# Two buffers for the value weights, and GpSimd's power for the reciprocal deviations, in a decoder layer

## The chip, the cores and the metric

The kernel runs on one core of a Trainium2 chip. The metric is the device time of one execution in microseconds (us), lower is better. Engines are named as in the profile: PE (TensorE matmuls), PEld (its weight loads), DVE (VectorE), ACT (ScalarE), POOL (GpSimd), SP (SyncE, which issues most of the DMAs). Every engine works through its own instructions in order; engines wait for each other by semaphores.

## What is computed

One decoder layer on x of 4 batches, 256 tokens, width 256, with three residual blocks, each followed by a layer norm without scale and shift:

```python
x = _layernorm(x + attention(x))             # 16 heads of 128: RMS norm of q and k, rope, softcap 50, causal softmax
x = _layernorm(x + ssm(ctx_1024, gate=x))    # selective scan: 256 channels x 16 states, gated by silu(x)
x = _layernorm(x + ffn(x))                   # 8 experts, the best 2 of each token weighted by their softmax
# _layernorm: (x - mean) / sqrt(var + 1e-5)
```

## The kernel before

**Stages.** After a prologue of some 47 us the attention runs by 4 groups of 4 heads (`i`) and, inside a group, by 4 batches (`u`, 0 to 3). One pass is a *unit*, written by a function `unit` on each of PE, ACT, DVE and POOL; U = 4i + u. Each unit also carries four steps (j) of the state scan, so that one group covers four of the 16 states. I call the units of a group the first to the fourth. Then come the 8 experts, two token halves each, and the last layer norm.

**Full precision by halves.** A matmul of weights and activations is done in three passes on a high and a low half in fp32r. ACT or DVE casts a raw fp32 tile into the high half (`split_high`, line 832; `expert_high`, 1071), and POOL subtracts that from the raw tile for the low half (`split_low`, 1370; `low_expert`, 1421; `low_x2`, 1415). While group i runs, the weights of group i+1 are split. Those of k and q (`wkq`) have two buffers by the group's parity; those of v (`wv`) have one. So v's cast waits at the end of the third unit until the fourth batch's values are projected (line 1103), and POOL's two low halves stand in the fourth unit, where PE projects the first values of the next group.

**PE in a unit.** `scores` and `values` by head, and between them projections for the next units (`fill`), transposes of k, q and o (`turn_k`, `turn_q`, `turn_o`), the spreading of the scan's inputs (`spread`, 338), and `project_out` (354). `values` waits for POOL's causal mask (`mask`, 1356).

**POOL in a unit.** Masks 0 to 3 on the exponentials, four sums of the scan's products (`sum_y`, 1362), `norm_factors` (1343: one power, exponent -0.5, over the squares' sums), `scale_q` (1348), and the low halves of weights. The order is written out in `unit` (1425).

**DVE in a unit.** For each scan step `scan_in`, `scan`, `scan_out`; for each head `invert_z` and `norm_o` (the normed output o_s); `squares_of` for the next units' norms (ss); `low_o`, `add_y`.

**The last group.** There the first two layer norms run beside the attention. x1 of a batch (`make_x1`, 994) is normed a unit later; ACT's `gate` makes silu of it, POOL's `gate_y` (1409) multiplies it into the scan's sum, PE turns that (`turn_gated`, 368), and x2 (`make_x2`, 999) adds, norms, is turned (`turn_x2`) and split for the experts. `layer_norm` (967) is a generator of steps on DVE for the two 128-token tiles of a batch: statistics, aggregate, variance plus epsilon (lx), a chain of 11 instructions on 128x2 numbers for the reciprocal deviation (a shift and a subtraction from a constant on the bits, then three Newton steps of three instructions; `chain_steps`, 854), and the apply, a `tensor_scalar` per tile. `beside(early)` puts one step of each running norm between the other DVE instructions.

```python
for n, make in enumerate(steps):
    if n:
        dve.wait_ge(s, at + n)
    make().then_inc(s, 1)
    yield
```

**The tail.** After the last expert, norms of the four batches run on DVE in turn (`mix`, 1082), and SP stores each batch.

Of the kernel before, what the change touches and what calls it, by code (L numbers as in the profile page):

```python
# [16 lines left out]
I32 = mybir.dt.int32  # L17
# [18 lines left out]
MAGIC = float(0x5F3759DF)  # L36
# [8 lines left out]
NEWTON = 3  # L45
CHAIN = 3 + 3 * NEWTON


def build(nc, xT, x, wkqv, woT, qw, kw, cosT, sinT, ctxT, in_projT, channels, x_projT,
          dt_projT, gate, experts, out):  # L50
    with ExitStack() as ctx:
# [22 lines left out]
        wv = sb("wv", [P, 2, KD * GW], F32R)  # L74
# [40 lines left out]
        lt = sb("lt", [P, B * NT])  # L115
# [12 lines left out]
        h_odd = sb("h_odd", [P, 2, KM, 512], F32R)  # L128
# [8 lines left out]
        wv_hl = wv[:, :, :].rearrange("p h (k n) -> p h k n", k=KD)  # L137
# [7 lines left out]
        h_hl = [xd_hl[:, :, :].rearrange("p h (m n) -> p h m n", m=KM), h_odd[:, :, :, :]]  # L145
# [46 lines left out]
        def w_hl(i, part):  # L192
            return wv_hl if part == V else wkq_hl[:, i % 2, :, part]
# [612 lines left out]
        def _(dve):  # L806
# [47 lines left out]
            def chain_steps(x, y, t, first, final, s, at):  # L854

                steps = [first]
                steps.append(lambda: dve.tensor_scalar(t.bitcast(I32), x.bitcast(I32), 1, None, ALU.logical_shift_right))
                steps.append(lambda: dve.tensor_scalar(y.bitcast(I32), t.bitcast(I32), -1.0, MAGIC, ALU.mult, ALU.add))  # L860
                for k in range(NEWTON):
                    dst = final if k == NEWTON - 1 else y
                    steps.append(lambda: dve.tensor_tensor(t, y, y, ALU.mult))
                    steps.append(lambda: dve.scalar_tensor_tensor(out=t, in0=t, scalar=-0.5, in1=x, op0=ALU.mult, op1=ALU.mult))
                    steps.append(lambda dst=dst: dve.scalar_tensor_tensor(out=dst, in0=t, scalar=1.5, in1=y, op0=ALU.add, op1=ALU.mult))
                for n, make in enumerate(steps):
                    if n:
                        dve.wait_ge(s, at + n)
                    make().then_inc(s, 1)
                    yield  # L870

            def run(steps, n=CHAIN):
                for _ in range(n):
                    next(steps, None)
# [92 lines left out]
            def layer_norm(buf, b, s_step, at, s_done):  # L967
# [14 lines left out]
                def first():  # L982
                    dve.wait_ge(s_step, at + 2)
                    return dve.tensor_scalar(lx[:, n], mv[:, n, 1], LN_EPS, None, ALU.add)
# [345 lines left out]
        def _(pool):  # L1330
# [94 lines left out]
            def unit(i, u, more, splits, ending=False):  # L1425
# [3 lines left out]
                if splits and u == B - 1:  # L1429
                    split_low(i + 1, V, 0)  # L1430
# [90 lines left out]
```

## Time and profile before

| | |
|---|---|
| median of 3 runs | 567.82 us (566.55 to 568.03) |
| the profiled execution | 567.15 us |
| its span, from the first to the last instruction | 565.4 us |
| busy: PE, PEld, DVE, ACT, POOL | 504.1, 434.7, 451.0, 359.7, 321.5 us |
| mean granted clock of TensorE | 0.953 |
| chain that ended last | PE 54%, DVE 18%, POOL 14%, ACT 6%, issue 5% |

Busy time is an average over stages that differ: a wait costs only where the waiting engine sets the pace of its stage. So the profile is read here by stretches, and in a stretch by what ended the waits of the engine that sets the pace. A row of a timeline gives start, duration, engine, line, operation, output<-input, shape and count, and in brackets the idle time ahead of it with the instruction that ended it. In a timeline "x2" joins neighbouring instructions of one kind.

### The profile page before, as it was taken

To read this page: it belongs to the slowest core of one execution; us is meant where nothing else is said; L and a number is where in the kernel's file an instruction comes from. 1 tells how busy PE (TensorE), PEld (TensorE's weight loads), DVE (VectorE), ACT (ScalarE), POOL (GpSimd) and SP (SyncE) were. 2 spreads that over 40 slices of the span, in tenths; PEclk is the share of its full clock that TensorE was granted. 3 is DMA by queue.
4 is the path that set the end of the run, shared out by engine and by line. 5 is a ranking of instruction groups with operands and counts; after the bars stand their busy time and mean duration, and the time that the engine had idled before them with its cause. 6 is when DMAs were issued, how large, how long until landed. Compare 5 with 4: busy or idle time off the path is not lost.

```text
span 565.4 us, 8583 instructions
## 1 busy us (share of the span) xinstructions
PE 504.1 (89%) x2992; PEld 434.7 (77%) x2992; DVE 451.0 (80%) x907; ACT 359.7 (64%) x794; POOL 321.5 (57%) x240
## 2 busy tenths in 40 slices
PE   4768999999999999999989997975589999999991
PEld 1446798888898878898978896764568888888881
DVE  2949889888889889889879899989899755654658
ACT  3897778877878877878877877864224532222220
POOL 2735987885987885987885973735430222022200
PEclk9897999999999999999999998976699999999997
DMA  9500011110011110010020000000110011110002
GB/s 280 184 1 1 0 38 39 39 38 1 0 39 38 39 38 1 1 38 1 2 90 24 0 2 1 0 2 1 56 57 2 8 60 46 56 57 1 0 1 75
DMA packets 16251, 19.17 MB, mean 34 GB/s; under 512 B 2248, under 2 KB 12624, under 8 KB 16208
## 3 DMA queue, kind: packets, MB, share of 16 engines
q1 hardware_dynamic: 15104, 16.00, 8.8%
q10 hardware_dynamic: 1104, 2.62, 1.2%
q8 instruction: 24, 0.39, 0.3%
q14 instruction: 19, 0.16, 0.1%
HBM read 17.57 MB, written 1.05 MB: 33 GB/s over the span
## 4 chain that ended last, share of the span: by engine, by line
PE 54%; DVE 18%; POOL 14%; ACT 6%; issue 5%; DMA 1%; DVEq 0%; SPq 0%; POOLq 0%; ACTq 0%
PE bank L248 13%; PE bank L250 13%; PE bank L249 13%; POOL rs L1346 5%; PE bank L306 4%; DVE hb L949 3%; PE bank L322 3%; POOL y_m L1368 3%; POOL qk L1354 2%; POOL pT L1359 2%; PE bank L333 2%; PE bank L345 2%; PE bank L323 2%; PE bank L335 1%; PE bank L334 1%
## 5 line engine op out<-in xcount | busy, mean ns | idle before, releaser
L1368 POOL TENSOR_TENSOR y_m<-y_m,hb 128x512 f32<-128x512 f32 x64 | 97.8, 1529 | 58.1 <-DVE hb L954 57.6
L949 DVE TENSOR_TENSOR_SCAN hb<-dA,hb 128x512 f32<-128x512 f32 x64 | 94.5, 1476 | 2.0
L1423 POOL TENSOR_TENSOR wkq<-wraw,wkq 128x1536 fp32r<-128x1536 f32 x8 | 28.0, 3499 | 84.0 <-DVE wkq L1074 84.0
L1359 POOL TENSOR_TENSOR pT<-pT,causal 128x256 f32<-128x256 f32 x64 | 57.0, 894 | 18.1 <-ACT pT L670 18.0
L678 ACT ACTIVATE dA<-delta,a_cur 128x255 f32<-128x255 f32 x128 | 59.5, 531 | 6.1 <-DVE a_cur L933 3.2
L772 ACT ACTIVATE dA<-bank 128x512 f32<-128x512 f32 x32 | 19.1, 598 | 67.9 <-PE bank L250 67.9
L248 PE MATMUL bank<-wkq,xhl 128*128 128x512 f32 x128 | 56.2, 439 | 4.5 <-POOL wkq L1373 4.2
L1346 POOL TENSOR_TENSOR rs<-ss,mhalf 128x16 f32<-128x16 f32 x16 | 49.3, 3084 | 16.1 <-DVE ss L852 16.0
L1238 DVE TENSOR_TENSOR qk<-dA,bank 128x512 f32<-128x512 f32 x32 | 22.0, 687 | 45.2 <-PE bank L250 45.2
L248 PE MATMUL bank<-xhl,wkq 128*128 128x512 f32 (+1 forms) x136 | 51.6, 380 | 2.9 <-POOL xhl L1419 1.8
L250 PE MATMUL bank<-wkq,xhl 128*128 128x512 f32 x128 | 51.5, 402 | 0.0
L249 PE MATMUL bank<-xhl,wkq 128*128 128x512 f32 (+1 forms) x136 | 51.3, 377 | 0.0
L250 PE MATMUL bank<-xhl,wkq 128*128 128x512 f32 (+1 forms) x136 | 51.2, 377 | 0.0
L249 PE MATMUL bank<-wkq,xhl 128*128 128x512 f32 x128 | 51.1, 399 | 0.0
L852 DVE TENSOR_REDUCE ss<-squares 128x4 f32<-128x516 f32 x64 | 43.5, 680 | 8.5 <-ACT squares L560 8.3
L663 ACT ACTIVATE pT<-bank,rs 128x256 f32<-128x256 f32 x64 | 30.1, 470 | 26.4 <-PE bank L323 26.4
L560 ACT ACTIVATE squares<-bank 128x512 f32<-128x512 f32 x64 | 38.1, 596 | 11.0 <-PE bank L250 10.3
L943 DVE TENSOR_TENSOR hb<-du,bank 128x512 f32<-128x512 f32 x64 | 43.6, 681 | 1.8 <-PE bank L345 1.8
L954 DVE TENSOR_TENSOR hb<-hb,bank 128x512 f32<-128x512 f32 x64 | 43.4, 679 | 0.8
L306 PE MATMUL bank<-ident,qk 128*128 128x128 f32 x256 | 36.6, 285 | 6.1 <-ACT kT L658 4.1
L248 PE MATMUL bank<-wo_hl,oT 128*128 128x256 f32 x128 | 38.4, 300 | 2.1 <-DVE oT L926 1.4
L658 ACT ACTIVATE kT<-bank,f_cur 128x128 f32<-128x128 f32 x128 | 34.7, 382 | 7.8 <-PE bank L306 7.8
(179 smaller groups left out, 1556.6 us busy)
## 6 DMA issues: line engine op xcount, KB each, us to landing
wraw<-in_experts SPq DMA_DIRECT2D x8, 768.0 KB, 4.8
wraw<-in_wkqv SPq DMA_DIRECT2D x9, 512.0 KB, 3.2
wo_raw<-in_woT SPq DMA_DIRECT2D x4, 512.0 KB, 4.8
wraw<-in_wkqv ACTq DMA_DIRECT2D x3, 512.0 KB, 8.8
y_acc<-in_x SPq DMA_DIRECT2D x1, 1024.0 KB, 8.6
out<-xn SPq DMA_DIRECT2D x4, 256.0 KB, 2.2
o_s<-in_xT ACTq DMA_DIRECT2D x1, 512.0 KB, 4.1
qT<-in_xT ACTq DMA_DIRECT2D x1, 512.0 KB, 5.8
```

Source lines behind the costliest of these rows:

```text
L248: pe.matmul(dst, s[HI], m[HI], start=n == 0, stop=False)
L249: pe.matmul(dst, s[HI], m[LO], start=False, stop=False)
L250: last = pe.matmul(dst, s[LO], m[HI], start=False, stop=n == len(pairs) - 1)
L306: last = pe.transpose(turn[n % 2][:, h * P:(h + 1) * P], src[:, h * DH:(h + 1) * DH], ident[:, :])
L678: last = act.activation(dA[:, j % 2, c, 1:T], delta[:, c, u * T + 1:(u + 1) * T], ACT.Exp, scale=a_cur[:, c, j:j + 1])
L852: dve.tensor_reduce(ss[:, par, x_, :], squares[:, x_ % 2], mybir.AxisListType.X, ALU.add).then_inc(s_squared, 1)
L943: dve.tensor_tensor(hb[:, j % 2], du[:, :, u * T:(u + 1) * T], bx(bc_bank[:, 0:T]), ALU.mult).then_inc(s_dbu, 1)
L949: dve.tensor_tensor_scan(h, dA[:, j % 2].rearrange("p c t -> p (c t)"), h, 0.0, ALU.mult, ALU.add).then_inc(s_scan, 1)
L954: dve.tensor_tensor(hb[:, j % 2], hb[:, j % 2], bx(bc_bank[:, T:2 * T]), ALU.mult).then_inc(s_bcfree, 1)
L1346: pool.tensor_tensor(rs[:, par], ss[:, par], mhalf[:, :, :], ALU.pow).then_inc(s_stat, 1)
L1359: pool.tensor_tensor(d, d, bcast(causal[:, :].rearrange("p (o t) -> p o t", o=1), [P, 2, P]), ALU.mult).then_inc(s_masked, 1)
L1368: pool.tensor_tensor(y, y, hb[:, j % 2], ALU.add).then_inc(s_ysum, 1)
```

## The change

The value weights get a second buffer by the group's parity; the tile `h_odd`, which held the hidden layer of odd expert slots, goes and lives in the even buffer. The cast of the next group's v moves from the end of the third unit to its first half and loses its wait. On POOL the two low halves of v move from the fourth unit to the third, and the second low half of q from the third to the second. Of the layer norms the chain of 11 DVE instructions goes; POOL raises lx to the power -0.5 in one instruction (`deviations`), for 12 norms (3 blocks, 4 batches). The generator keeps three steps for it: epsilon, and two in which DVE issues nothing.

```diff
-        wv = sb("wv", [P, 2, KD * GW], F32R)
+        wv = sb("wv", [P, 2, 2, KD * GW], F32R)
-        h_odd = sb("h_odd", [P, 2, KM, 512], F32R)
+        h_odd = wv[:, 0].rearrange("p h (m n) -> p h m n", m=KM)
-            return wv_hl if part == V else wkq_hl[:, i % 2, :, part]
+            return wv_hl[:, i % 2] if part == V else wkq_hl[:, i % 2, :, part]
...
 # DVE, layer_norm
-                def first():
-                    dve.wait_ge(s_step, at + 2)
-                    return dve.tensor_scalar(lx[:, n], mv[:, n, 1], LN_EPS, None, ALU.add)
-                yield from chain_steps(lx[:, n], ln_r[:, n], lt[:, n], first, ln_r[:, n], s_step, at + 2)
-                dve.wait_ge(s_step, at + 2 + CHAIN)
+                dve.wait_ge(s_step, at + 2)
+                dve.tensor_scalar(lx[:, n], mv[:, n, 1], LN_EPS, None, ALU.add).then_inc(s_step, 1)
+                yield
+                yield
+                yield
+                dve.wait_ge(s_step, at + 4)
...
 # DVE, unit
                     if splits and u == at:
-                        if part == V:
-                            dve.wait_ge(s_copied, (U + 1) * NF + NF)
                         split_high(i + 1, part)
...
                 weights(K, 0)
+                weights(V, 2)
                 ahead(3)
...
-                weights(V, 2)
                 ahead(1)
...
 # POOL
+            def deviations(b, s_step, at):
+                n = slice(NT * b, NT * (b + 1))
+                pool.wait_ge(s_step, at + 3)
+                pool.tensor_tensor(ln_r[:, n], lx[:, n], mhalf[:, 0, 0:NT], ALU.pow).then_inc(s_step, 1)
...
 # POOL, unit
                 mask(U, 1)
-                if splits and u == B - 1:
-                    split_low(i + 1, V, 0)
+                if ending and u >= 2:
+                    deviations(u - 2, s_b[u - 2], 1)
+                if ending and u >= 1:
+                    deviations(u - 1, s_a[u - 1], 0)
                 sum_y(U, u, 0)
-                if splits and u == B - 1:
-                    split_low(i + 1, V, 1)
...
                 if splits and u == 2:
-                    split_low(i + 1, Q, 1)
+                    split_low(i + 1, V, 0)
                 sum_y(U, u, 1)
...
                 if splits and u == 1:
                     split_low(i + 1, Q, 0)
+                    split_low(i + 1, Q, 1)
+                if splits and u == 2:
+                    split_low(i + 1, V, 1)
...
                 if ending and u == 3:
+                    deviations(3, s_a[3], 0)
                     low_x2(1)
...
 # POOL, after the last unit
+            deviations(2, s_b[2], 1)
             low_expert(1, 1)
             low_x2(2)
+            deviations(3, s_b[3], 1)
             for i in range(1, E // 2):
                 for p in range(2):
                     low_expert(i * 2 + p, p)
+            for b in range(B):
+                deviations(b, s_c[b], 0)
```

Line numbers of the changed kernel are some 20 lower. On POOL, from the splits of the third unit to the last mask of the fourth, before (1373 is a split, 1368 a sum, 1359 a mask, 1346 the norm factors' power):

```order
L1373 TENSOR_TENSOR wkq<-wraw,wkq 128x512
L1368 TENSOR_TENSOR y_m<-y_m,hb 128x2x256 x3
L1359 TENSOR_TENSOR pT<-pT,causal 128x2x128 x2
L1373 TENSOR_TENSOR wv<-wraw,wv 128x512
L1368 TENSOR_TENSOR y_m<-y_m,hb 128x2x256
L1373 TENSOR_TENSOR wv<-wraw,wv 128x512
L1359 TENSOR_TENSOR pT<-pT,causal 128x2x128
L1346 TENSOR_TENSOR rs<-ss,mhalf 128x16
L1359 TENSOR_TENSOR pT<-pT,causal 128x2x128
```

The same stretch of POOL with the change (1350 is a split, 1345 a sum, 1336 a mask, 1323 the norm factors' power):

```order
L1350 TENSOR_TENSOR wv<-wraw,wv 128x512
L1345 TENSOR_TENSOR y_m<-y_m,hb 128x2x256
L1350 TENSOR_TENSOR wv<-wraw,wv 128x512
L1345 TENSOR_TENSOR y_m<-y_m,hb 128x2x256 x2
L1336 TENSOR_TENSOR pT<-pT,causal 128x2x128 x2
L1345 TENSOR_TENSOR y_m<-y_m,hb 128x2x256
L1336 TENSOR_TENSOR pT<-pT,causal 128x2x128
L1323 TENSOR_TENSOR rs<-ss,mhalf 128x16
L1336 TENSOR_TENSOR pT<-pT,causal 128x2x128
```

Both wv splits now stand in the third unit, on either side of the second sum, and nothing but a sum stands between the masks of the fourth. On POOL in the last group's fourth unit, from the sum behind the last mask, before (1419 is the low half of x2, 1423 that of an expert, 1413 the gate product):

```order
L1368 TENSOR_TENSOR y_m<-y_m,hb 128x2x256
L1419 TENSOR_TENSOR xhl<-u_s,xhl 128x2x256
L1423 TENSOR_TENSOR wkq<-wraw,wkq 128x1536
L1413 TENSOR_TENSOR du<-y_m,delta 128x2x256
L1368 TENSOR_TENSOR y_m<-y_m,hb 128x2x256
L1419 TENSOR_TENSOR xhl<-u_s,xhl 128x2x256
L1368 TENSOR_TENSOR y_m<-y_m,hb 128x2x256
L1423 TENSOR_TENSOR wkq<-wraw,wkq 128x1536
```

The same with the change (1390 is the new power; 1402, 1406 and 1396 are the low halves of x2 and of an expert and the gate product):

```order
L1345 TENSOR_TENSOR y_m<-y_m,hb 128x2x256
L1402 TENSOR_TENSOR xhl<-u_s,xhl 128x2x256
L1406 TENSOR_TENSOR wkq<-wraw,wkq 128x1536
L1396 TENSOR_TENSOR du<-y_m,delta 128x2x256
L1345 TENSOR_TENSOR y_m<-y_m,hb 128x2x256
L1390 TENSOR_TENSOR ln_r<-lx,mhalf 128x2
L1402 TENSOR_TENSOR xhl<-u_s,xhl 128x2x256
L1345 TENSOR_TENSOR y_m<-y_m,hb 128x2x256
L1390 TENSOR_TENSOR ln_r<-lx,mhalf 128x2
L1406 TENSOR_TENSOR wkq<-wraw,wkq 128x1536
```

The low half of x2 of batch 1 now stands behind the power of batch 3's first norm, and the second expert's low half behind the power of batch 2's second norm. On DVE in the same unit, from the second scan product to low_o, before (954 is the product, 865, 863 and 864 are Newton steps, 989 the apply, 959 invert_z, 964 norm_o, 926 low_o):

```order
L954 TENSOR_TENSOR hb<-hb,bank 128x512
L865 SCALAR_TENSOR_TENSOR ln_r<-lt,ln_r 128x2
L863 TENSOR_TENSOR lt<-ln_r 128x2
L989 TENSOR_SCALAR xn<-xn,mv,ln_r 128x256 x2
L864 SCALAR_TENSOR_TENSOR lt<-lt,lx 128x2
L959 RECIPROCAL rz<-bank 128x2
L865 SCALAR_TENSOR_TENSOR ln_r<-lt,ln_r 128x2
L964 TENSOR_TENSOR o_s<-bank,rz 128x2x128
L989 TENSOR_SCALAR y_acc<-y_acc,mv,ln_r 128x256 x2
L926 TENSOR_TENSOR oT<-bank,oT 128x4x128 x2
```

The same with the change (932, 937, 942 and 904 are the product, invert_z, norm_o and low_o, 1053 is the second expert's cast):

```order
L932 TENSOR_TENSOR hb<-hb,bank 128x512
L937 RECIPROCAL rz<-bank 128x2
L942 TENSOR_TENSOR o_s<-bank,rz 128x2x128
L904 TENSOR_TENSOR oT<-bank,oT 128x4x128 x2
L1053 CAST wkq<-wraw 128x1536
```

The Newton steps are gone, and both applies have moved ahead, to the places behind the first and the second invert_z of the unit.

## Rows read from the trace of the kernel before

**Rows 1.** Table by stretches: bounds, length, busy us (count) of each engine, clock, DMA.

```profile
114.36:137.14 22.78, 21.06 (x134) 18.06 (x133) 18.82 (x32) 17.04 (x42) 17.03 (x13) 1.00 0.07 24
...
178.49:198.78 20.29, 20.29 (x135) 18.24 (x133) 17.64 (x29) 17.18 (x42) 15.53 (x12) 1.00 0.07 27
...
283.21:305.98 22.77, 21.11 (x134) 18.08 (x133) 18.79 (x32) 17.05 (x42) 17.02 (x13) 1.00 0.22 70
...
326.73:353.29 26.56, 23.12 (x138) 20.05 (x137) 25.31 (x52) 20.59 (x45) 15.83 (x13) 0.94 0.00 1
353.29:379.39 26.10, 21.33 (x131) 18.93 (x130) 24.03 (x62) 19.72 (x43) 14.60 (x12) 0.87 0.00 1
379.39:410.42 31.03, 18.18 (x90) 15.83 (x89) 28.26 (x63) 11.49 (x24) 14.42 (x11) 0.67 0.08 26
...
440.00:554.00 114.00, 113.18 (x666) 100.36 (x664) 67.98 (x145) 34.48 (x58) 21.05 (x6) 1.00 0.09 28
```

**Rows 2.** Timeline of PE, fourth unit of the second group.

```profile
207.21 0.47 PE L248 MATMUL bank<-wv,xhl 128*128 128x512 f32 x1 [1.06 <-POOL wv L1373]
...
212.28 0.49 PE L333 MATMUL bank<-v_s,pT 128*128 128x129 f32 x2 [0.52 <-POOL pT L1359]
```

**Rows 3.** Timeline of POOL in the same unit.

```profile
205.80 1.26 POOL L1373 TENSOR_TENSOR wv<-wraw,wv 128x512 fp32r<-128x512 f32 x1
...
207.71 3.82 POOL L1346 TENSOR_TENSOR rs<-ss,mhalf 128x16 f32<-128x16 f32 x1
211.51 0.72 POOL L1359 TENSOR_TENSOR pT<-pT,causal 128x256 f32<-128x256 f32 x1
```

**Rows 4.** Timelines of ACT and PE, batches 1 and 2 of the last group.

```profile
342.88 1.06 ACT L652 ACTIVATE oT<-bank 128x512 fp32r<-128x512 f32 x2
...
348.46 0.70 PE L372 MATMUL bank<-ident,du 128*128 128x128 f32 x4 [2.17 <-POOL du L1413]
...
369.24 1.85 PE L306 MATMUL bank<-ident,o_s 128*128 128x128 f32 x8 [2.57 <-DVE o_s L964]
```

**Rows 5.** Timelines of POOL, DVE and PE, batch 3 of the last group.

```profile
394.88 3.46 POOL L1423 TENSOR_TENSOR wkq<-wraw,wkq 128x1536 fp32r<-128x1536 f32 x1
...
394.98 3.37 DVE L864 SCALAR_TENSOR_TENSOR lt<-lt,lx 128x2 f32<-128x2 f32 x1
...
398.95 1.97 PE L306 MATMUL bank<-ident,o_s 128*128 128x128 f32 x8 [5.19 <-DVE o_s L964]
```

**Rows 6.** Timeline of DVE, third unit of the second group.

```profile
184.96 0.69 DVE L852 TENSOR_REDUCE ss<-squares 128x4 f32<-128x516 f32 x1 [0.71 <-ACT squares L560]
...
198.63 0.69 DVE L835 CAST wv<-wraw 128x1024 fp32r<-128x1024 f32 x1
```

**Rows 7.** Timeline of POOL behind the first unit of the third group.

```profile
244.63 2.05 POOL L1359 TENSOR_TENSOR pT<-pT,causal 128x256 f32<-128x256 f32 x2 [0.40 <-ACT pT L670]
```

**Rows 8.** Timelines of POOL and DVE, batch 1 of the last group; a group by line.

```profile
334.25 2.91 POOL L1346 TENSOR_TENSOR rs<-ss,mhalf 128x16 f32<-128x16 f32 x1 [0.70 <-DVE ss L852]
...
335.63 1.23 DVE L949 TENSOR_TENSOR_SCAN hb<-dA,hb 128x512 f32<-128x512 f32 x1
...
L1404 POOL MEMSET pool_mark<- 128x1 f32 x1 | 0.1, 98 | 0.0
```

**Rows 9.** Timelines of POOL and PE at the entry of the experts.

```profile
409.11 1.26 POOL L1419 TENSOR_TENSOR xhl<-u_s,xhl 128x512 fp32r<-128x512 f32 x1 [1.09 <-ACT xhl L694]
...
410.42 0.50 PE L248 MATMUL bank<-xhl,wkq 128*128 128x512 f32 x1 [1.84 <-POOL xhl L1419]
...
418.91 0.47 PE L248 MATMUL bank<-xhl,wkq 128*128 128x512 f32 x1 [1.03 <-DVE qk L1238]
...
422.93 0.66 PE L380 MATMUL bank<-ident,xn 128*128 128x128 f32 x4 [1.05 <-DVE xn L989]
```

**Rows 10.** Timeline of DVE in the tail.

```profile
557.17 0.24 DVE L984 TENSOR_SCALAR lx<-mv 128x2 f32<-128x2 f32 x2
...
561.37 1.38 DVE L989 TENSOR_SCALAR xn<-xn,mv,ln_r 128x256 f32<-128x256 f32 x4
```

More of the change, by code:

```diff
@@ L35 @@
 SCORE_SCALE = DH ** 0.5 / CAP
-MAGIC = float(0x5F3759DF)
 HI, LO = 0, 1
@@ L44 @@
 K_TURN, O_TURN, Q_TURN, Y_TURN, TURNS, EVACS, FIRST = 0, 2, 4, 6, 7, 6, 4
-NEWTON = 3
-CHAIN = 3 + 3 * NEWTON
 def build(nc, xT, x, wkqv, woT, qw, kw, cosT, sinT, ctxT, in_projT, channels, x_projT,
@@ L114, in build @@
         lx = sb("lx", [P, B * NT])
-        lt = sb("lt", [P, B * NT])
         gl = sb("gl", [P, B * NT, E])
@@ L136, in build @@
         wkq_hl = wkq[:, :, :, :].rearrange("p s h (x k n) -> p s h x k n", x=2, k=KD)
-        wv_hl = wv[:, :, :].rearrange("p h (k n) -> p h k n", k=KD)
+        wv_hl = wv[:, :, :, :].rearrange("p s h (k n) -> p s h k n", k=KD)
         wf_raw = wraw[:, :].rearrange("p (s m k n) -> p s m k n", s=2, m=3, k=KD)
@@ L144, in build @@
         sg = dA[:, :, :, :].rearrange("p s c t -> p s (c t)")
-        h_hl = [xd_hl[:, :, :].rearrange("p h (m n) -> p h m n", m=KM), h_odd[:, :, :, :]]
+        h_odd = wv[:, 0].rearrange("p h (m n) -> p h m n", m=KM)
+        h_hl = [xd_hl[:, :, :].rearrange("p h (m n) -> p h m n", m=KM), h_odd]
         h32 = qk[:, :, :].rearrange("p (r m) n -> p r m n", r=2)
@@ L852, in squares_of, with run @@
                 dve.tensor_reduce(ss[:, par, x_, :], squares[:, x_ % 2], mybir.AxisListType.X, ALU.add).then_inc(s_squared, 1)
[L854 to L872, printed above, removed]
+            def run(steps, n):
                 for _ in range(n):
```

## The prediction

> **What bounds the kernel now.** I read the table by stretches first [rows 1]: one row for a unit (a head group with a batch), from the first score matmul of the unit to that of the next. In the third unit of a group PE is busy for all of its 20.29 us; in the fourth it has 22.78 and 22.77 us for the same matmuls, in the first and the last of three such units. In the last head group the units take 26.56, 26.10 and (up to the first expert matmul) 31.03 us; there DVE is busy 25.31, 24.03 and 28.26 us and PE only 18.18 of the last 31.03. The experts after 440 take 114.00 us with PE busy 113.18. So PE sets the pace in the first three groups but for the fourth unit, DVE with POOL in the last group, and PE again in the experts.
>
> Then the timeline of PE in one fourth unit [rows 2]: it waits 1.06 us for POOL's low half of wv and 0.52 us for the last mask. POOL shows why [rows 3]: the two wv splits stand ahead of the power for the norm factors, and the last mask comes behind that, at 211.51. Without those 2.5 us the mask comes that much sooner, and with it the turns that close the unit.
>
> In the last group I read who ended each PE wait [rows 4, 5]. In batch 1 PE waits 2.17 us for the gate product on POOL, in batch 2 2.57 us and in batch 3 5.19 us for o_s from DVE. In batch 3 DVE is full, and one Newton step of 128x2 takes 3.37 us: it begins just after POOL's expert split (394.88) and ends with it. This is the pattern to keep in mind: such a DVE instruction stands still while POOL works on a big tile.
>
> **The change, part by part.** All terms are against the profiled execution, 567.15 us (span 565.4), 0.67 below the median of 567.82.
>
> *The wv split, 7.0 us.* In unit 4 POOL loses two splits; the unit can fall to unit 3's 20.29 us, so 2.48 us is the most. I take 2.33, since unit 4 keeps its own f_cur and group columns; three units give 7.0 (5.0 to 7.4). The split's work goes elsewhere. DVE's cast (0.69) leaves the end of unit 3 and stands now ahead of a reduce that waits 0.71 us for ACT [rows 6]: free. POOL's first wv split takes the place of a q split, the second follows the second sum, and a q split goes to unit 2. Unit 1 has had that load (a split ahead of the second sum, two behind it), and POOL still waited 0.40 us for ACT after it [rows 7]: free. If that cover were gone, each of 9 moved instructions would cost up to 1.3 us. The raw loads on SP's queue wait for splits that are all earlier now; the first expert load comes about a unit sooner.
>
> *The power's price.* No row shows a power over two columns. Below stands POOL's smallest instruction, 0.098 us; above, the power over 16 columns, 2.91 us [rows 8]. POOL's time follows the columns: a 128x512 subtract takes 1.26 [rows 3], 128x1536 3.46 us [rows 5]. So (2.91 - 0.10) x 2/16 + 0.10 = 0.45 us, my estimate; it is the same operation, so I scale it rather than take the small row. Twelve of them replace 12 x 11 = 132 DVE instructions. Does a power stop DVE as the expert split does? In rows 8 a scan (two SBUF inputs) runs inside the 2.91 us power from 335.63 to 336.86 and is done before the power is, at 337.16: no.
>
> The Trainium skill says otherwise (SBUF — State Buffer, Who interferes with whom): a DVE instruction with two SBUF inputs and a GpSimd one that reads SBUF exclude each other for the whole instruction. The trace agrees for subtracts and sums, as the 3.37 us step shows, and not for the power. By that rule 12 powers would stop DVE for up to 12 x 0.45 = 5.4 us; by the row for nothing. I go by the row and keep the rule as a rival.
>
> *Batch 1 of the last group, 0.5 us (0 to 1).* The chain's steps leave DVE and o_s comes 0.7 us or more earlier, but ACT loads a table and makes the gate before it copies oT (342.88, rows 4), and that stays. low_o, the scan's last product, sum and gate product follow: PE's wait for the gate product ends about 0.5 us sooner. The new power sits on POOL ahead of sum 0; mask 2 and the norm factors stand behind it. POOL waits 0.70 us for ss ahead of the norm factors [rows 8], so 0.45 is hidden.
>
> *Batch 2, 0.6 us (-0.5 to 1.2).* o_s can be ready 2 us sooner, but ACT's table, gate and copies again allow only 1.0. Two powers stand ahead of sum 0, and x2's normalisation of batch 0 now falls beside that sum, which may hold it up to 1.2 us and the second value matmul behind it. I take off 0.4.
>
> *Batch 3 to the first expert, 4.7 us (3 to 5.4).* Before, o_s is done at about 398.8, 19.4 us into the unit. 22 steps leave DVE: the blocked one (3.4 us), and some 3.5 us of others. The applies of x2 and x1 come early and may be held for 1.3 us by POOL's sum, so o_s comes 5.3 to 6.8 us sooner. Part is lost again: POOL's expert split of 3.46 us now meets DVE's second expert cast, which waits for it and has the scan behind it; and on POOL the low half of x2 of batch 1 stands behind the power of x1 of batch 3. That power needs add, statistics, aggregate and epsilon first, while before the low half started at 409.11, at once after ACT's copy. PE waits for it at 410.42 [rows 9]. That costs 1.4 to 1.8 us, counted in. Going through queue by queue I get 4.3 to 5.4 us. A higher clock (0.67 granted on average in this stretch, between its levels of 1.2 and 2.4 GHz) is not counted.
>
> *Entry of the experts, 1.9 us (0.5 to 2.1).* PE waits 1.03 us for the first hidden product and 1.05 us for x2 of batch 2 [rows 9], both behind the chains on DVE. Now a power and one apply lead there. The expert split of slot 1 starts about 1.5 us later, behind a power, but ends ahead of PE's need.
>
> *Tail, 2.2 us (1 to 2.9).* From the epsilon of the last two batches (557.17) to the end of the last applies (562.75) it takes 5.6 us [rows 10]. Now the applies of batches 0 and 1 (1.39) move ahead of the aggregates: epsilon at about 558.45, hand over 0.1, two powers 0.9, the last apply 0.7 and its wait 0.1: 560.25. That is 2.5; for hand overs I take 2.2.
>
> Sum: 7.0 + 0.5 + 0.6 + 4.7 + 1.9 + 2.2 = 16.9 us. 567.15 - 16.9 = 550.25; with the 0.67 to the median, **551 us**.
>
> **Rivals.** *The power has a flat price (slower).* If two columns cost the 2.91 us of 16, POOL's queue is what everyone waits for. Of the 12 powers some 8.8 count: 0.8 in batch 1, 2 in batch 2, 3 in batch 3, 1 at the entry, 2 in the tail. Each costs 2.46 us more than I take: 21.6 - 16.9 = 4.7 us slower, 572.5. It decides from 0.45 + 16.9/8.8 = 2.4 us on. For it: the power's only row is some 176 ns a column, where subtracts show about 2, so nothing is known of how that time arises. Against: POOL's other rows go by columns. 4%.
>
> *The chain was not the bound.* In the last group the same waits may end on ACT's tables and POOL's sums, and batch 3 gives only the 0.5 us of batch 1. Then 7.0 + 0.5 + 0.6 + 0.5 + 0.5 + 2.2 = 11.3: 556.5. For it: batch 1, where ACT pins oT. Against: the 5.19 us wait on DVE. 14%.
>
> *The split only moves the stall.* POOL in units 2 and 3 gets so late that the wv term is nothing: 9.9 us remain, 558. Against: unit 1's row. 5%.
>
> *The power stops DVE.* By the mechanism of the 3.37 us step, were a power to act like a subtract, 8 of 12 on the path take 0.45 each: 3.6 us, 554.5. For it, that step; against, the scan. 10%. It is the case of the Trainium skill's rule above (SBUF — State Buffer, Who interferes with whom).
>
> **How the numbers follow.** My forecast has 67%. Its terms' good ends add up to about 20 us, so with the clock 546; the bad ends, of which not all fall together, and the second rival reach 557.5. That leaves out the first and third rivals and some 10% of misjudged terms: 546 to 557.5 holds 8 in 10. A change of under 0.3%, 1.7 us, can't be told from none. The first rival gives slower, 4%; a price of the power near 2.4 us, or several bad ends together, gives same, 3%; the rest is faster, 93%.
>
> **What would show it.** Fourth units of 20.3 to 20.6 us, with no PE wait for wv, and units 2 and 3 unchanged: right. Rows of a 128x2 power of 0.3 to 0.6 us: right; over 1 us: the flat price. DVE busy some 6 us less in batch 3, PE's 5.19 us wait for o_s below 1 us, the stretch up to the first expert near 26 us, low x2 right behind a power. Scans beside powers at 1.2 us: the row holds. The tail after the last matmul about 2 us shorter. I am wrong if batches 1 to 3 of the last group (83.69 us in rows 1) stay over 82 us with short powers.

## The result and the profile after

The changed kernel takes 552.99 us (median of 4 runs, 552.82 to 554.97) against 567.92 for the kernel before on the same chip: ratio 0.9754, 95% interval 0.9729 to 0.978. The forecast was 551 us, range 546 to 557.5. The profiled execution has a span of 551.3 us (before: 565.4). By stages, each from the first matmul named to the next:

| Stage | before | after | difference | term of the prediction |
|---|---|---|---|---|
| start to batch 1 of the last group | 326.73 | 318.79 | -7.94 | -7.0 |
| batch 1 | 26.56 | 26.26 | -0.30 | -0.5 |
| batch 2 | 26.10 | 26.81 | +0.71 | -0.6 |
| batch 3, to the first expert matmul | 31.03 | 27.78 | -3.25 | -4.7 |
| experts, to the end of the last matmul | 143.57 | 142.66 | -0.91 | -1.9 |
| tail | 11.41 | 9.00 | -2.41 | -2.2 |
| span | 565.4 | 551.3 | -14.1 | -16.9 |

The table by stretches of the changed kernel, as [rows 1]: bounds, length, busy us (count) of PE, PEld, DVE, ACT and POOL, granted clock, DMA share, GB/s. First a fourth unit, then batches 1 to 3, then the first 5.4 us of the experts:

```profile
114.03:134.33 20.30, 20.30 (x134) 18.23 (x133) 18.13 (x33) 16.97 (x42) 13.35 (x11) 1.00 0.01 2
...
318.79:345.05 26.26, 23.00 (x139) 20.03 (x138) 21.79 (x41) 20.53 (x45) 16.45 (x14) 0.94 0.00 1
345.05:371.86 26.81, 22.11 (x131) 19.29 (x129) 20.81 (x40) 19.64 (x43) 15.97 (x14) 0.87 0.00 1
371.86:399.64 27.78, 15.49 (x91) 13.16 (x89) 23.66 (x44) 11.51 (x24) 18.21 (x15) 0.85 0.09 29
...
399.64:405.00 5.36, 5.36 (x13) 4.25 (x14) 4.50 (x7) 0.60 (x1) 4.73 (x3) 0.50 0.01 3
```

The fourth unit is as full as the third now. In batches 1 to 3 DVE is busy for 3.5, 3.2 and 4.6 us less than before, but only batch 3 is much shorter, and there the granted clock rose too, from 0.67 [rows 1] to 0.85. Two groups of POOL by line (busy us, mean ns, idle before):

```profile
L1323 POOL TENSOR_TENSOR rs<-ss,mhalf 128x16 f32<-128x16 f32 x16 | 46.7, 2917 | 13.8 <-DVE ss L848 13.5
...
L1390 POOL TENSOR_TENSOR ln_r<-lx,mhalf 128x2 f32<-128x2 f32 x12 | 9.4, 795 | 28.9 <-DVE lx L961 28.9
```

The new power over 2 columns takes 795 ns on average (median 706), not 450.

Timelines of batch 2: ACT's table load, gate and copies of oT, and PE's wait behind them.

```profile
359.62 1.28 ACT L682 ACT_TABLE_LOAD   x1
360.91 0.63 ACT L682 ACTIVATE delta<-y_acc 128x512 f32<-128x512 f32 x1
361.45 1.06 ACT L648 ACTIVATE oT<-bank 128x512 fp32r<-128x512 f32 x2
...
358.63 1.06 PE L302 MATMUL bank<-ident,o_s 128*128 128x128 f32 x8 [0.57 <-DVE o_s L942]
362.81 1.25 PE L302 MATMUL bank<-ident,qk 128*128 128x128 f32 x8 [3.11 <-DVE oT L904]
```

PE's wait for o_s fell from 2.57 us [rows 4] to 0.57, and a wait of 3.11 us came behind it.

Timelines of batch 3 (DVE, POOL, PE), and of the entry of the experts:

```profile
378.09 1.70 DVE L1053 CAST wkq<-wraw 128x1536 fp32r<-128x1536 f32 x1
...
379.80 1.46 DVE L968 TENSOR_SCALAR y_acc<-y_acc,mv,ln_r 128x256 f32<-128x256 f32 x2
...
396.62 1.23 DVE L927 TENSOR_TENSOR_SCAN hb<-dA,hb 128x512 f32<-128x512 f32 x1
...
378.94 2.17 POOL L1336 TENSOR_TENSOR pT<-pT,causal 128x256 f32<-128x256 f32 x2
...
396.79 1.55 POOL L1390 TENSOR_TENSOR ln_r<-lx,mhalf 128x2 f32<-128x2 f32 x1 [1.06 <-DVE lx L961]
398.32 1.26 POOL L1402 TENSOR_TENSOR xhl<-u_s,xhl 128x512 fp32r<-128x512 f32 x1
...
381.74 0.77 PE L329 MATMUL bank<-v_s,pT 128*128 128x129 f32 x2 [2.51 <-DVE o_s L942]
...
386.53 1.78 PE L302 MATMUL bank<-ident,o_s 128*128 128x128 f32 x8 [0.30 <-DVE o_s L942]
...
399.64 0.80 PE L244 MATMUL bank<-xhl,wkq 128*128 128x512 f32 x1 [4.27 <-POOL xhl L1402]
```

The 5.19 us wait of [rows 5] is 0.30. In its place stand 2.51 us earlier (DVE's cast and applies beside POOL's two masks) and, at the entry, 4.27 us where [rows 9] had 1.84: the low half of x2 of batch 1 queues behind a power that first waited 1.06 us for DVE and then took 1.55 us in place of 0.71, beside a scan.

The tail on DVE, as [rows 10]:

```profile
546.15 0.30 DVE L961 TENSOR_SCALAR lx<-mv 128x2 f32<-128x2 f32 x2
547.13 1.54 DVE L968 TENSOR_SCALAR xn<-xn,mv,ln_r 128x256 f32<-128x256 f32 x4 [0.68 <-POOL ln_r L1390]
```

From the last epsilon to the end of the last applies it takes 2.5 us, before 5.6.

### The profile page after: what moved, and what is told of

Same layout as the page of the kernel before. It is cut to its first block, busy times and chain, and to the rows that moved or that the text cites. A ratio compares the mean times of both kernels' runs of the same rounds, so it can differ in the third digit from the quotient of the medians.

```text
span 551.3 us, 8460 instructions
## 1 busy us (share of the span) xinstructions
PE 501.7 (91%) x2992; PEld 435.5 (79%) x2992; DVE 431.4 (78%) x775; ACT 359.1 (65%) x794; POOL 331.4 (60%) x252
## 4 chain that ended last, share of the span: by engine, by line
PE 67%; POOL 13%; DVE 8%; ACT 7%; issue 4%; DMA 1%; POOLq 0%; DVEq 0%; SPq 0%; ACTq 0%
PE bank L244 16%; PE bank L246 16%; PE bank L245 16%; PE bank L302 5%; PE bank L318 4%; POOL y_m L1345 3%; POOL rs L1323 3%; POOL qk L1331 2%; PE bank L341 2%; PE bank L319 2%; PE bank L329 2%; POOL wo_hl L1356 2%; PE bank L331 2%; PE bank L330 2%; POOL pT L1336 1%
## 5 line engine op out<-in xcount | busy, mean ns | idle before, releaser
L1345 POOL TENSOR_TENSOR y_m<-y_m,hb 128x512 f32<-128x512 f32 x64 | 99.2, 1550 | 46.6 <-DVE hb L932 45.7
L1336 POOL TENSOR_TENSOR pT<-pT,causal 128x256 f32<-128x256 f32 x64 | 58.9, 925 | 18.3 <-ACT pT L666 18.2
L244 PE MATMUL bank<-xhl,wkq 128*128 128x512 f32 (+1 forms) x136 | 52.8, 388 | 4.3 <-POOL xhl L1402 4.3
L1323 POOL TENSOR_TENSOR rs<-ss,mhalf 128x16 f32<-128x16 f32 x16 | 46.7, 2917 | 13.8 <-DVE ss L848 13.5
L245 PE MATMUL bank<-xhl,wkq 128*128 128x512 f32 (+1 forms) x136 | 52.3, 385 | 0.0
L246 PE MATMUL bank<-xhl,wkq 128*128 128x512 f32 (+1 forms) x136 | 52.2, 384 | 0.0
L302 PEld LDWEIGHTS bank<-ident,qk 128*128 128x128 f32 x256 | 29.4, 143 | 13.4 <-DVE oT L904 6.6
```

The source lines that it names most:

```text
L244: pe.matmul(dst, s[HI], m[HI], start=n == 0, stop=False)
L245: pe.matmul(dst, s[HI], m[LO], start=False, stop=False)
L246: last = pe.matmul(dst, s[LO], m[HI], start=False, stop=n == len(pairs) - 1)
L302: last = pe.transpose(turn[n % 2][:, h * P:(h + 1) * P], src[:, h * DH:(h + 1) * DH], ident[:, :])
L1323: pool.tensor_tensor(rs[:, par], ss[:, par], mhalf[:, :, :], ALU.pow).then_inc(s_stat, 1)
L1336: pool.tensor_tensor(d, d, bcast(causal[:, :].rearrange("p (o t) -> p o t", o=1), [P, 2, P]), ALU.mult).then_inc(s_masked, 1)
```

## Experiments

All times are medians beside runs of the kernel before on the same chip; since chips differ by about 1 us, ratios are compared (the changed kernel: 0.9754).

**Each half alone.** The kernel before with the split's half of the change, then with the powers' half:

```diff
-        wv = sb("wv", [P, 2, KD * GW], F32R)
+        wv = sb("wv", [P, 2, 2, KD * GW], F32R)
...
-                if splits and u == B - 1:
-                    split_low(i + 1, V, 0)
+                if splits and u == 2:
+                    split_low(i + 1, V, 0)
```

> The kernel before with two wv buffers and the moved splits, and the Newton chains left on DVE. Theory (the two halves of the change add up, and the split's half is what the starts of the units in the changed kernel show): the last group's batch 1, which began at 326.73 us before and begins at 318.79 in the changed kernel, begins at 318.8 here too, and everything behind it takes as long as before, so 7.9 us less than before: 567.9 - 7.9 = 560.0 us (559.3 to 560.7). In the fourth units the power over 128x16 takes 2.91 us in place of 3.82, since it no longer starts inside a scan. Rival 1 (part of the 7.9 comes from the powers or from the shorter program): the split gives the 7.0 us of the prediction or less, 561 us or more. Rival 2 (the stall is only moved, and comes back in the last group): over 563 us.

```diff
-                yield from chain_steps(lx[:, n], ln_r[:, n], lt[:, n], first, ln_r[:, n], s_step, at + 2)
...
+                pool.tensor_tensor(ln_r[:, n], lx[:, n], mhalf[:, 0, 0:NT], ALU.pow).then_inc(s_step, 1)
```

> The kernel before with the powers alone; wv keeps its one buffer and its splits their old place. Theory (the halves add up): the changed kernel's 14.9 us less the 7.9 of the split leave 7.0 to 6.2 us for the powers: 567.9 - 6.6 = 561.3 us (560.6 to 562.0), all of it behind the start of the last group. In batch 3 PE waits over 4 us for the low half of x2 of batch 1, as in the changed kernel. Rival (the two halves get into each other's way, on POOL's queue in the last group or by the clock): the powers alone give the 9.9 us that the prediction summed up for them, 558 us, and then the changed kernel lost 3 us by the combination.

Measured: 560.28 us, ratio 0.9878 (0.984 to 0.9915), and 561.08 us, 0.9895 (0.9864 to 0.9925). The product of the two is 0.977, that of the whole change 0.9754: the halves add up within the intervals. With the split alone batch 1 begins at 319.50, not at the 318.8 that I expected, and batches 1 to 3 take 26.57, 26.56 and 31.17 us, 0.6 in all over the kernel before, so at most that much of the stall comes back there. With the powers alone the fourth units keep 22.77 us and PE waits 4.28 us at the entry.

The two also show how the fourth unit's 2.48 us came about. POOL and DVE in the first fourth unit, with the powers alone (old split) and then with the split alone:

```profile
121.83 1.26 POOL L1352 TENSOR_TENSOR wv<-wraw,wv 128x512 fp32r<-128x512 f32 x1
123.05 0.72 POOL L1338 TENSOR_TENSOR pT<-pT,causal 128x256 f32<-128x256 f32 x1
123.75 3.82 POOL L1325 TENSOR_TENSOR rs<-ss,mhalf 128x16 f32<-128x16 f32 x1
...
123.60 1.27 DVE L927 TENSOR_TENSOR_SCAN hb<-dA,hb 128x512 f32<-128x512 f32 x1
```

```profile
121.96 2.91 POOL L1344 TENSOR_TENSOR rs<-ss,mhalf 128x16 f32<-128x16 f32 x1
...
123.38 1.23 DVE L949 TENSOR_TENSOR_SCAN hb<-dA,hb 128x512 f32<-128x512 f32 x1
```

With the old split the power starts 0.15 us after a scan and takes 3.82 us; with the new one it starts before the scan and takes 2.91, and the scan beside it 1.23. So 0.9 us of the fourth unit's 2.48 is the power's own.

**The queue at the entry.** Two lines of POOL's order exchanged in the changed kernel:

```diff
-                    deviations(3, s_a[3], 0)
                     low_x2(1)
+                    deviations(3, s_a[3], 0)
```

> The changed kernel with two lines of POOL's queue exchanged: the low half of x2 of batch 1 ahead of the power for x1 of batch 3. Theory (the order of POOL's queue costs the entry of the experts, and the clock doubles the cost): the low half starts when ACT's copy is done and POOL's sum has ended, at 395.75 us in place of 398.32, PE's wait of 4.27 us falls to about 1.7, and with a wait that short the granted clock stays at 1.00 over the first 5.4 us of the experts, where it is 0.50 now. That is 2.5 us, and up to 2.8 us for the clock: 553.0 - 5 = 548 us (547 to 549.5). Rival 1 (queue order alone, the clock falls all the same): 550.5 us, with the first hidden products again at 0.43 us each and PEclk near 0.5 there. Rival 2 (x2 of batch 2 and the hidden products of DVE are what the entry waits for, whatever PE does before): 552.5 to 553 us, with new PE waits behind 400 us.

Measured: 552.5 us, ratio 0.9741 (0.971 to 0.9772): no gain that can be told. POOL, DVE and PE at the entry:

```profile
396.02 1.26 POOL L1402 TENSOR_TENSOR xhl<-u_s,xhl 128x512 fp32r<-128x512 f32 x1 [0.51 <-ACT xhl L690]
...
402.28 3.44 POOL L1406 TENSOR_TENSOR wkq<-wraw,wkq 128x1536 fp32r<-128x1536 f32 x1
...
402.34 3.85 DVE L968 TENSOR_SCALAR xn<-xn,mv,ln_r 128x256 f32<-128x256 f32 x2 [0.82 <-POOL ln_r L1390]
...
397.34 0.50 PE L244 MATMUL bank<-xhl,wkq 128*128 128x512 f32 x1 [1.84 <-POOL xhl L1402]
406.94 0.77 PE L244 MATMUL bank<-xhl,wkq 128*128 128x512 f32 x1 [2.18 <-DVE qk L1215]
```

The theory on the queue holds as far as it goes: the wait falls from 4.27 to 1.84 us, batch 3 to 25.62 us, and the clock is 1.00 from 398 to 404. But rival 2 was behind it: DVE's apply of x2 of batch 2 stands still beside POOL's expert split and ends at 406.1 as in the changed kernel, so PE waits there, and the clock falls around that wait (0.50 from 407 to 410) and once more later (0.50 from 431 to 434). So I cut the split in three:

```diff
+                if e == 1:
+                    for m in range(3):
+                        last = pool.tensor_tensor(wf_hl[p][:, LO, m], wf_raw[:, p, m], wf_hl[p][:, HI, m].bitcast(F32), ALU.subtract)
+                    last.then_inc(s_esplit, 1)
```

> The low half of x2 of batch 1 ahead of the power, as in the run before that exchanged these two, and POOL's expert split of slot 1 (128x1536, 3.44 us) cut into three instructions of 128x512. In that run the gain at the entry was lost again: DVE's apply of x2 of batch 2 took 3.85 us beside the split, the first hidden product on DVE came behind it, and PE waited 2.18 us for it at 406.94. Theory (the apply stands still for as long as one POOL instruction lasts): with three pieces the apply takes 1.5 to 2.5 us in place of 3.85, PE's wait of 2.18 us falls below 1, and with it the low clock behind it (0.50 from 407 to 410) is gone: 552.5 - 1.3 - 1.5 = 549.7 us (549 to 551). Rival 1 (pieces that follow each other at once hold DVE as one instruction does): the apply takes 3.8 us again, 552.5 us. Rival 2 (PE then waits for the pieces themselves, the split ends later): 552 to 553 us with a PE wait for POOL's split.

```profile
401.77 3.84 POOL L1408 TENSOR_TENSOR wkq<-wraw,wkq 128x512 fp32r<-128x512 f32 x3
...
401.83 2.65 DVE L968 TENSOR_SCALAR xn<-xn,mv,ln_r 128x256 f32<-128x256 f32 x2 [0.82 <-POOL ln_r L1390]
...
405.71 0.47 PE L244 MATMUL bank<-xhl,wkq 128*128 128x512 f32 x1 [1.46 <-DVE qk L1215]
```

Measured: 551.55 us, 0.9711 (0.9681 to 0.9741). The apply falls from 3.85 to 2.65 us and PE's wait to 1.46, both less than I expected, and the low clock behind the wait stays (0.50 from 407 to 409). The mechanism holds: each of the apply's two halves takes as long as the piece that it meets (1.37 and 1.35 us beside pieces of 1.28 and 1.31). As a time it isn't shown, for the intervals of this run, of the one before it and of the changed kernel overlap.

**The gate on ACT.** In the changed kernel, and then in the kernel before:

```diff
-                if ending and u in (1, 2):
-                    gate(u - 1)
                 for t in range(NT):
                     k = (O_TURN if after else 0) + t
                     copy_turned(oT[:, HI], t, n0 + k, count + k)
+                if ending and u in (1, 2):
+                    gate(u - 1)
```

> The changed kernel with ACT's gate of batches 0 and 1 (a table load of 1.28 us and the gate, 0.63) moved behind the two copies of oT in units 1 and 2 of the last group. Theory (with o_s early, ACT's gate is what pins the middle of batch 2): the copies start at 359.7 us in place of 361.45, PE's wait of 3.11 us for the low half of oT falls below 1.5, and the granted clock does not fall to 0.50 at 364.0, so that the output projection of batch 2 (from 366.58 to 371.86, 5.28 us) takes 3.4 us again as before the change. Batch 1 gains about 1 us, batch 2 1.5 and 1.9 by the clock: 553.0 - 4.4 = 548.6 us (547.5 to 550.5). Rival 1 (the gate product, which needs the gate and the third sum on POOL, takes the wait over): PE waits 1 to 2 us longer for the gate product and the gain is under 1 us, 552 to 553 us. Rival 2 (the wait goes, the clock falls all the same): about 550.5 us.

> The kernel before with the one edit of the gate run: ACT's gate of batches 0 and 1 behind the copies of oT. Theory (the gate became the limit of batch 2 only through the change, since before o_s itself was late): batch 2 gains at most 0.5 us (its copies start at 370.31 us, 0.2 after the transposes they copy), batch 1 1 to 2 us; 567.8 - 2 = 565.8 us (564.8 to 567). Rival (the gate held up both batches in the kernel before just as much): 3 us a batch as in the gate run, 562 us.

Measured on the changed kernel: 549.33 us, 0.9692 (0.9656 to 0.9729). On the kernel before: 567.71 against 567.18, 1.0012 (0.9999 to 1.0025): nothing. ACT and PE in batch 2 of the changed kernel with the edit, and the table row of its batches 1 and 2:

```profile
356.82 1.13 ACT L648 ACTIVATE oT<-bank 128x512 fp32r<-128x512 f32 x2
357.98 1.28 ACT L682 ACT_TABLE_LOAD   x1
359.27 0.63 ACT L682 ACTIVATE delta<-y_acc 128x512 f32<-128x512 f32 x1
...
358.98 1.97 PE L302 MATMUL bank<-ident,qk 128*128 128x128 f32 x8 [1.90 <-DVE oT L904]
362.75 0.66 PE L368 MATMUL bank<-ident,du 128*128 128x128 f32 x4 [0.59 <-POOL du L1396]
...
319.15:342.45 23.30, 21.12 (x138) 18.54 (x137) 20.12 (x39) 20.41 (x45) 16.52 (x14) 1.00 0.01 1
342.45:366.08 23.63, 20.57 (x130) 18.16 (x129) 20.57 (x44) 19.62 (x43) 15.97 (x14) 0.93 0.00 1
```

And ACT in batch 2 of the kernel before with the edit:

```profile
370.33 1.23 ACT L652 ACTIVATE oT<-bank 128x512 fp32r<-128x512 f32 x2 [1.70 <-PE bank L306]
```

In this profiled execution (547.26 us, the fastest of four) the edit is worth 3 us a batch, in the median 3.7 us in all. More than half of the 3 us is the clock: PE's turn of the gate product comes 1.4 and 1.2 us sooner into batches 1 and 2, and the output projection from there on takes 3.30 and 3.33 us at 1.00 in place of 4.86 and 5.28 at 0.65 and 0.59. PE's 3.11 us wait fell to 1.90, not below 1.5 as I expected, and batch 1 gained 3 us where I expected 1.

In the kernel before the edit is worth nothing, also not the 1 to 2 us that I expected of batch 1. In batch 2 ACT then sits idle for 1.70 us until PE has o_s turned. In batch 1 the copies start 0.6 us sooner into the batch, but the gate product still waits for POOL's sum, and PE turns it 21.73 us into the batch with the edit and without. So ACT's gate became the limit of batches 1 and 2 by the change: o_s, freed on DVE, met the next engine.

**The clock in batch 2.** The changed kernel a second time:

> The changed kernel itself, profiled a second time. Theory (the 26.81 us of batch 2 hang on where the low clock falls: in the first profile it fell on all of the output projection): batch 2 takes 25.6 to 25.9 us here, as in the three experiments that left its instructions alone, and batch 1 26.2 to 27.0; the sum of both 52 to 53 us; the time 553.0 us (552 to 554). Rival (batch 2 of the changed kernel is slower for a reason of its own): 26.8 us again.

Measured: 553.66 us, 0.9762 (0.9743 to 0.978); batch 2 took 26.71 us. My theory fell as I put it: it isn't one odd profile. What differs can be read, though. The granted clock in batch 2, here and in the run with the three pieces, which leaves the instructions of batch 2 alone:

```profile
358.00:364.00 6.00, 2.31 (x19) 1.77 (x17) 4.36 (x7) 5.13 (x10) 2.56 (x3) 1.00 0.00 0
365.00:371.00 6.00, 5.07 (x24) 4.66 (x24) 5.03 (x8) 3.51 (x6) 3.45 (x3) 0.50 0.02 4
```

```profile
358.00:362.00 4.00, 1.58 (x13) 1.16 (x11) 3.04 (x4) 3.97 (x8) 2.34 (x3) 1.00 0.00 0
363.00:368.00 5.00, 4.22 (x19) 3.82 (x20) 3.66 (x5) 3.30 (x6) 2.50 (x2) 0.50 0.00 2
369.00:372.00 3.00, 3.00 (x26) 2.95 (x26) 1.98 (x6) 0.05 (x1) 1.16 (x1) 1.00 0.00 0
```

Around the same 3.11 us of idle PE the clock falls to 1.2 GHz between 364 and 365 in one, a microsecond behind the end of that wait (363.45), and between 362 and 363 in the other, ahead of its end (363.26). In the first the low stretch lies on nearly the whole output projection; in the second most of it is over by the time the projection starts (367.03), and the batch takes 25.67 us. So it is in three more runs with these instructions: 25.69 (the queue run), 25.85 (the cast run, below) and 25.55 (the powers alone). In all four the clock falls 16 to 17 us into the batch, in the two profiles of the changed kernel some 19 us into it. Why it falls some 2 us earlier or later isn't shown by any run.

**The cast in batch 3.**

```diff
-                if not after:
-                    dve.wait_ge(s_copied, U * NF + NF)
-                    expert_high(0, 1)
...
                 norm_o(U, 3)
                 if not after:
+                    dve.wait_ge(s_copied, U * NF + NF)
+                    expert_high(0, 1)
```

> The changed kernel with DVE's first expert cast (128x1536) moved in the last unit from behind the first normalisation of o to behind the fourth. Theory (in batch 3 the cast and the applies of x1 share their time with POOL's two masks, and PE's 2.51 us wait for o_s is theirs): without the cast between them the second normalisation of o ends about 1.7 us sooner, PE's wait falls from 2.51 to about 0.8 us, and the cast runs in DVE's idle 1.84 us ahead of the low half of oT. POOL's expert split starts behind the cast, at about 386.5 where it is 387.2 now: no loss. If the clock then does not fall at 381 us, the o transposes and the two value products run at 1.00 as well, some 2 us more. 553.0 - 1.7 = 551.3 us, with the clock 549.5. Rival 1 (the wait only moves to the next normalisation or to POOL's expert split): 552.5 to 553.5 us. Rival 2 (the cast in its new place delays the low half of oT and what follows): 554 us or more.

Measured: 553.34 us, 0.9741 (0.9712 to 0.9769), batch 3 27.94 us: rival 1. PE in batch 3:

```profile
380.42 0.46 PE L329 MATMUL bank<-v_s,pT 128*128 128x129 f32 x2 [1.80 <-DVE o_s L942]
...
393.99 0.50 PE L341 MATMUL bank<-xd_hl,sel 128*128 128x256 f32 x2 [2.18 <-DVE hb L932]
399.19 0.79 PE L244 MATMUL bank<-xhl,wkq 128*128 128x512 f32 x1 [4.26 <-POOL xhl L1400]
```

The 2.51 us wait falls to 1.80, where I expected 0.8, and 2.18 in place of 1.17 us come back at the last scan's product: the second cast, now right behind POOL's later split, took 2.87 us.

**What a power weighs.** Each power twice:

```diff
+                pool.tensor_tensor(lt[:, n], lx[:, n], mhalf[:, 0, 0:NT], ALU.pow)
                 pool.tensor_tensor(ln_r[:, n], lx[:, n], mhalf[:, 0, 0:NT], ALU.pow).then_inc(s_step, 1)
```

> The changed kernel with every one of its 12 powers issued twice on POOL, the first time into a spare tile; each costs 0.68 to 0.71 us more. It measures how many of the 12 lie on the path that sets the end. Theory A (as the changed kernel's rows show: the powers of batches 1 and 2 of the last group are covered by ACT's gate, and those of batch 3, the entry and the tail are not): two in batch 3, one ahead of the low half of x2, one at the entry, two in the tail, 6 x 0.69 = 4.1 us more: 557.1 us. Theory B (the count of 8.8 in the prediction): 6.1 us more, 559.1 us. Theory C (only the tail's two and the one ahead of the low half of x2): 2.1 us, 555.1 us.

Measured: 557.77 us, 0.9807 (0.9762 to 0.9853). Against the ratio of the changed kernel that is 3.0 us, by the spans of the profiles 4.7. The interval is too wide to choose by the time: A (4.1 us) and C (2.1) lie in it, B (6.1) at its edge. A's places, and with them C's, are wrong: batches 1 to 3 grew by 1.5, 1.1 and 1.1 us and the tail by 1.1, while the experts took 0.4 less. Of batch 1's growth only 0.5 us comes ahead of the output projection; the rest is the projection itself, 5.89 us at a clock of 0.51 for 4.86 at 0.65. In batch 2 it is 0.9 ahead of the projection. ACT's copies of oT start 0.5 and 0.9 us later into the two batches. So ACT's gate doesn't cover the powers of batches 1 and 2, as I had it: it comes later itself.

**All together.** The four edits (gate, cast, queue, pieces); the same without the cast; and the four with slot 0's split in pieces too (`if e < 2` for `if e == 1`):

> The changed kernel with all four edits: the gate behind the copies of oT, the cast behind the fourth normalisation, the low half of x2 of batch 1 ahead of the power, and the expert split of slot 1 in three pieces. If each acts on its own wait the gains add up: from 549.3 us of the gate run, less 1.7 for the cast, less 2.2 to 3.5 for the entry: 544 to 545.5 us. If the edits meet the same next wait (DVE's chain of batch 3, or the clock), 546.5 to 549 us.

> The changed kernel with three edits: gate behind the copies, low half of x2 ahead of the power, expert split of slot 1 in three pieces; the cast stays in its old place. Theory (moving the cast gains nothing by itself, since the second cast and the scan behind it then wait for POOL's expert split): 545.7 us as with all four (545 to 547). Rival (with the other three edits the cast's place counts): 547.5 to 548.5 us.

> All four edits, and POOL's expert split of slot 0 in three instructions of 128x512 as well. There DVE's second expert cast takes 2.61 us in place of 1.6 beside the split of 3.47 us, and the scan stands behind it. Theory (a DVE instruction waits for the POOL instruction that it meets, not for the whole split): the cast takes 1.6 to 2.0 us, PE's 2.04 us wait for the scan's product falls to about 1.3: 545.7 - 0.7 = 545 us. Rival (the split as a whole takes 0.4 us longer in pieces, and the gate product and the low half of x2 stand behind it): no gain, 545.5 to 546.5 us.

Measured: 545.67 us, 0.9605 (0.9572 to 0.9639); 546.39 us, 0.9645 (0.962 to 0.9671); 546.68 us, 0.964 (0.9623 to 0.9657). The first is the fastest median of all; the three can't be told apart with certainty, and the cast's place is open. The first lies between the two ranges that I had named for it. It takes 7.3 us off the changed kernel by the medians (552.99 to 545.67), 8.5 by the ratios, about as much as the split. In the last run the cast does what was expected, and the gain is lost again (DVE, POOL and PE):

```profile
383.35 1.65 DVE L1053 CAST wkq<-wraw 128x1536 fp32r<-128x1536 f32 x1
...
381.67 4.48 POOL L1406 TENSOR_TENSOR wkq<-wraw,wkq 128x512 fp32r<-128x512 f32 x3 [0.89 <-DVE wkq L1053]
...
388.01 0.50 PE L341 MATMUL bank<-xd_hl,sel 128*128 128x256 f32 x2 [1.00 <-DVE hb L932]
...
399.68 0.76 PE L244 MATMUL bank<-xhl,wkq 128*128 128x512 f32 x1 [1.41 <-DVE qk L1213]
```

The cast is back at 1.65 us and PE's wait at 1.00 (2.04 with one piece); batch 3 is 0.7 us shorter, and the experts take 2.9 us longer: PE waits 1.41 us there, where the run with the four edits has no such wait, and the clock is low in two stretches (0.50 from 399.3 to 402.6 and from 423.2 to 426.5) instead of one. In the executions profiled that is more than the cast gave; what caused it isn't shown.

## Why the prediction was right, and where its terms were not

The forecast of 551 us is 2.0 under the median, and the main ways that it named, the fourth units, batch 3 and the tail, are the ones that the time went. That it came so near is in part luck: the clock gave 2.0 us in batch 3 that were not counted and took time in batch 2 and at the entry. Term by term:

- **The wv split, 7.0.** Measured 7.4 in three fourth units (22.78, 22.76, 22.77 to 20.30, 20.28, 20.31); the second and third units stayed within 0.15 us, as I said the moved splits would be covered. The split-alone run confirms it. The stage's 7.94 has 0.4 more in this profile, since the first unit begins at 46.53 us for 46.90 before; in the second profile of the changed kernel batch 1 begins at 319.64. The step "POOL loses two splits of 1.26" was incomplete: 0.9 of the 2.48 is the power that no longer starts beside a scan. The 3.82 us of [rows 3] beside the 2.91 of [rows 8] showed that before, and I passed over it.
- **The power's price, 0.45.** Mis-sized: 0.706 median. With 2.91 us for 16 columns that is 0.158 us a column and 0.39 at the start; I had put the start at 0.10, a memset's. The flat price is excluded.
- **Does a power stop DVE?** No: beside powers scans take 1.23 us. The reverse, which I didn't ask, is so: a scan that runs stops a power that starts, 1.55 us for 0.71 and 3.82 for 2.91. The Trainium skill (SBUF — State Buffer, Who interferes with whom) says that the issue order decides who blocks; for the scan that comes first the trace agrees (3.82 us for 2.91). For the power that comes first it doesn't (1.23 us for the scan), though the page gives the shared pair of ports to whoever issues first for the whole instruction.
- **Batch 1, 0.5.** Measured 0.3; ACT pins it, as said.
- **Batch 2, 0.6.** Measured -0.7, and -0.6 in the second profile of the changed kernel; four other runs with these instructions gained 0.2 to 0.6. That "ACT's table, gate and copies allow only 1.0" was right: PE's output projection began 1.2 us sooner into the unit (366.58 - 345.05 = 21.53 against 376.00 - 353.29 = 22.71). What failed is that a projection which starts sooner also ends sooner: it took 5.28 us at a clock of 0.59 in place of 3.39 at 1.00. PE's new wait of 3.11 us sits ahead of it, and with that wait cut to 1.90 in the gate run the projection is back at 3.33; how much of it the low clock hits differs from run to run for a reason that stays open. I counted the clock only as a possible gift.
- **Batch 3, 4.7.** Measured 3.25, in three parts. o_s came 4.9 us sooner into the unit (5.3 to 6.8 forecast); PE's 2.51 us wait at the masks I had not seen. From o_s to the end of ACT's copy of x2 of batch 1 it took 7.91 us in place of 10.14: 2.0 of these 2.2 us are the output projection, which ran at half speed before and at full speed now, the gift of the clock that I hadn't counted (rows below). From that copy to the first expert matmul it took 5.26 us in place of 1.39. So the mis-sized step is the low half of x2 on POOL: counted at 1.4 to 1.8 us, it came 3.9 later behind the copy, 1.3 of it by POOL's sum, which now ends behind the copy, and 2.6 by the power, which waited 1.06 us for its input and was held by a scan for 0.84. Without the clock's gift the batch would have gained some 1.2 us (my estimate, 3.25 less 2.0).
- **Entry, 1.9.** Measured 0.9. The waits of [rows 9] went, but PE ran its first 5.4 us at half speed behind the 4.27 us wait; before, it entered at 1.00. And "the expert split of slot 1 ends ahead of PE's need" looked at PE alone: the split held the apply of x2 of batch 2 for 3.88 us, which the queue run then laid bare.
- **Tail, 2.2.** Measured 2.4.
- **The signs named.** Fourth units, scans beside powers, the low half of x2 and the tail look as said. The power's 0.706 us lies between the two values named for it, DVE has 4.6 us less to do in batch 3 where I said some 6, and the batch takes 27.78 us for some 26. Batches 1 to 3 take 80.85 us, under the 82 that would have shown me wrong.

The output projection of batch 3 as a row of the table by stretches, before and then after:

```profile
402.33:407.31 4.98, 4.98 (x25) 4.98 (x26) 4.25 (x4) 1.15 (x2) 1.86 (x2) 0.54 0.01 2
...
389.72:392.66 2.94, 2.94 (x24) 2.94 (x25) 2.90 (x3) 1.16 (x2) 2.48 (x2) 1.00 0.14 34
```

Batch 2 and the entry fell short by one step: each stall was taken off by itself, and PE's granted clock was left as it was. In the two profiles of the changed kernel idle time and low clock went from places where PE had little to do to dense matmuls. In batch 3 the clock helped, and POOL's queue cost twice what was counted.

## What to carry to other kernels

When work leaves the engine that a stage waits for, look at once which engine hands over next, and move that work too: here one ACT line, worthless before, gave 3.7 us behind the change. When a stall goes, look where PE's clock is low afterwards: the gain can be lost, or doubled, by that. In a queue that runs in order, what an early consumer waits for must not stand behind an instruction with a long chain of inputs. Cut a long GpSimd instruction where a short DVE one of the path can meet it: the DVE one waits for the piece, not for the whole. What that gives in time no run here shows clear of its noise.

## What the runs showed that I had not expected

- A GpSimd power waits for a running DVE scan, and a scan doesn't wait for a running power: 3.82 against 2.91 us and 1.55 against 0.71, while the scan takes 1.22 to 1.23 inside a power.
- A split in three pieces of 128x512 takes 3.84 us beside one apply and 4.48 beside a cast, a product and the start of a scan, where the whole took 3.44 to 3.48. Beside the apply the pieces take 1.28 to 1.32 us each, and DVE waits for them; beside the cast the third piece, which starts while the cast runs, takes 2.02.
- At the entry a PE wait of 1.84 us was followed by a clock of 1.00, one of 4.27 us by 0.50; in the run with all four edits a wait of 1.64 us was followed by a low stretch too (0.57 on average from 392 to 396). The length of the last wait alone doesn't tell.
